# Row maxima of the first group from the query and key halves where they lie

## The diff under test

In group 0, `scores_for_max` reads `qT_h`, `qT_l`, `kT_h` and `kT_l` directly: three multiplies of 32 rows a head, where the four heads of a chunk lie in the four blocks of 32 partitions, instead of one multiply of 96 rows on the stacked copies. The copies of ScalarE, VectorE and GpSimd that stacked for group 0 are gone; twelve transfers stack the queries and twelve the keys of batch 0, from SyncE's queue. They are wanted only by the first score chunk. The keys of batch 1 are computed in two halves, around the transposes of the maxima. The mask transposes go to the head of SyncE's queue, and the loads of x groups 2 and 3 behind the stacking. The second layer norm, the weight sums, the projection weights' split and the statistics of later tiles take other places in their engines' order.

The lines of the declaration of semaphores are left out.

```diff
@@ -376,11 +376,12 @@
 
             def stack_q_first():
 
-                for c in range(CC):
-                    sp.wait_ge(S["act_q"], c + 1)
+
+                sp.wait_ge(S["dve_ql"], CC)
+                for n, part in enumerate((qT_h, qT_l, qT_h)):
                     for i in range(HPC):
-                        sp.dma_start(qst[2 * D:3 * D, HPC * c + i, :], qT_h[D * i:D * (i + 1), c, :])\
-                            .then_inc(S["qst_in0" if c < 2 else "qst_in"], 16)
+                        sp.dma_start(qst[D * n:D * (n + 1), i:HEADS:HPC, :], part[D * i:D * (i + 1), :, :])\
+                            .then_inc(S["qst_in0"], 16)
 
             def stack_q(g):
 
@@ -441,12 +442,14 @@
 
 
             store_mask(0)
+            transpose_mask(0, first=True)
             stack_q_first()
+            sp.dma_start(wp_raw, wproj.rearrange("(k p) n -> p k n", p=P)).then_inc(S["ld_wp"], 16)
+            stack_k(0)
+            stack_max(0)
             load_x0(2)
-            sp.dma_start(wp_raw, wproj.rearrange("(k p) n -> p k n", p=P)).then_inc(S["ld_wp"], 16)
             load_x0(3)
-            transpose_mask(0, first=True)
-            stack_max(0)
+            sp.wait_ge(S["kst_in"], 16 * HPC * 3)
             stack_k(1)
             sp.wait_ge(S["pe_v"], 3)
             load_piece(0)
@@ -585,13 +588,8 @@
             pool.wait_ge(S["ld_mask"], 32)
             nc.gpsimd.tensor_copy(mask_bv[:, :, 0:KEYS], mask_uv[:, 0:GT, :]).then_inc(S["pool_mask"], 1)
             pool.wait_ge(S["pool_mask"], 1)
-            pool.wait_ge(S["dve_kT"], CC)
-            for i in range(HPC):
-
-                pool.wait_ge(S["pool_zero"], 5 + i)
-                nc.gpsimd.tensor_copy(kst[D:2 * D, 0, i:HEADS:HPC, 0:KEYS], kT_h[0][D * i:D * (i + 1), :, :])\
-                    .then_inc(S["pool_zero"], 1)
-            pool.wait_ge(S["pool_zero"], 5 + HPC)
+
+            pool.wait_ge(S["dve_mt"], 1)
             pool.wait_ge(S["ld_bc"], 64)
             bias(0, first=True)
 
@@ -605,7 +603,7 @@
                 outputs_low(g, 1, CC)
                 if first:
                     pool.wait_ge(S["dve_half"], 1)
-                    pool.wait_ge(S["kst_in"], 16 * HPC * 3)
+                    pool.wait_ge(S["kst_in"], 16 * HPC * 6)
                 ternary(g, first)
 
             turn(0, first=True)
@@ -682,9 +680,9 @@
                     nc.scalar.activation(xn[:, t, :], src, ACT.Identity, scale=ln_r[:, bass.ds(GT * g + t, 1)],
                                          bias=ln_nmr[:, bass.ds(GT * g + t, 1)]).then_inc(S["xn"], 1)
 
-            def abs_sums():
-
-                for n in range(8):
+            def abs_sums(first, end):
+
+                for n in range(first, end):
                     act.wait_ge(ld_sum[n % 4], 16 * (n // 4) + 16)
                     nc.scalar.activation(quarters[n], quarters[n], ACT.Abs, accum_out=abs_part[:, n:n + 1])\
                         .then_inc(S["act_sum"], 1)
@@ -738,22 +736,9 @@
 
             def evacuate_q_first():
 
-                def high(c):
+                for c in range(CC):
                     act.wait_ge(S["pe_q"], c + 1)
                     nc.scalar.activation(qT_h[:, c, :], bank[c], ACT.Copy, scale=1.0 / WSCALE).then_inc(S["act_q"], 1)
-
-                def rows(c):
-                    act.wait_ge(S["act_q"], c + 1)
-                    for i in range(HPC):
-                        nc.scalar.copy(qst[0:D, HPC * c + i, :], qT_h[D * i:D * (i + 1), c, :]).then_inc(S["act_qst"], 1)
-
-                for c in range(2):
-                    high(c)
-                    rows(c)
-                high(2)
-                high(3)
-                rows(2)
-                rows(3)
 
 
             smp = Chain(act, S["smp_step"])
@@ -813,22 +798,20 @@
                 .then_inc(ld_wkv[1], 16)
             act.dma_start(bp_bc[:, :], bproj.rearrange("(a n) -> a n", a=1).broadcast_to([P, C])).then_inc(S["ld_bc"], 16)
             load_quarter(0)
-            act.wait_ge(S["dve_kT"], CC)
-            for i in range(HPC):
-                nc.scalar.copy(kst[0:D, 0, i:HEADS:HPC, 0:KEYS], kT_h[0][D * i:D * (i + 1), :, :])\
-                    .then_inc(S["act_qst"], 1)
             for n in range(1, 4):
                 load_quarter(n)
             act.dma_start(g_bc[:, :], ln_g.rearrange("(a n) -> a n", a=1).broadcast_to([P, C])).then_inc(S["ld_bc"], 16)
             act.dma_start(b_bc[:, :], ln_b.rearrange("(a n) -> a n", a=1).broadcast_to([P, C])).then_inc(S["ld_bc"], 16)
             act.dma_start(bits[:, :], c_bits).then_inc(S["ld_bc"], 16)
             evacuate_q_first()
-            abs_sums()
+            abs_sums(0, 5)
+            act.wait_ge(S["ld_wp"], 16)
+            nc.scalar.activation(wp_h, wp_raw, ACT.Copy, scale=WSCALE).then_inc(S["act_wp"], 1)
+            abs_sums(5, 6)
             act.wait_ge(S["dve_lnrest"], 1)
             normalise(1)
-            act.wait_ge(S["ld_wp"], 16)
-            nc.scalar.activation(wp_h, wp_raw, ACT.Copy, scale=WSCALE).then_inc(S["act_wp"], 1)
             for b in range(BATCH):
+                abs_sums(6 + b, 7 + b)
                 act.wait_ge(S["pe_v"], b + 2)
                 nc.scalar.copy(vmain[:, b, :], bank[V_MAIN[b]]).then_inc(S["act_v"], 1)
             group(0, first=True)
@@ -1068,11 +1051,6 @@
                 tt(xnT_l[:, :, cols], bank[X_BANK0[t]].rearrange("p (k n) -> p k n", k=CC), xnT_h[:, :, cols],
                    ALU.subtract).then_inc(S["xn_low"], 1)
             split_k(0)
-            dve.wait_ge(S["dve_kT"], CC)
-            for i in range(HPC):
-                copy(kst[2 * D:3 * D, 0, i:HEADS:HPC, 0:KEYS], kT_l[0][D * i:D * (i + 1), :, :])\
-                    .then_inc(S["dve_ones"], 1)
-
             def abs_totals():
 
                 dve.wait_ge(S["act_sum"], 8)
@@ -1109,9 +1087,6 @@
             def row_maxima(ch, g, first=False):
 
                 for k in range(2 * GT):
-                    if first and k == 2:
-                        ch.wait()
-                        ln_first(ch, GT, GT, GT).then_inc(S["dve_lnrest"], 1)
                     t, cp, quad = max_unit(k, first)
                     dve.wait_ge(S["pe_a"], 8 * g + k + 1)
                     src = quad[:, :].rearrange("p (i n) -> p i n", i=HPC)[:, :, 0:2 * SLOTS]
@@ -1189,14 +1164,14 @@
                     x1_sum(g - 1, 2)
                 maxima_out(g, first)
                 if first:
+                    ch.wait()
+                    ln_first(ch, GT, GT, GT).then_inc(S["dve_lnrest"], 1)
+                    split_k(1)
                     dve.wait_ge(S["pool_zero"], 2)
                     values_rest()
-                    split_k(1)
-                    ln_stats(2 * GT, 2 * GT)
-                    abs_totals()
                     dve.wait_ge(S["act_wp"], 1)
                     stt(wp_l, wp_raw, WSCALE, wp_h, ALU.mult, ALU.subtract).then_inc(S["dve_wp"], 1)
-                    ln_stats(4 * GT, GT)
+                    abs_totals()
                 else:
                     x1_sum(g - 1, 3)
                     dve.wait_ge(S["dve_x1"], GT * g)
@@ -1210,9 +1185,9 @@
                             gammas(ch)
                     head_out(ch, g, c, first)
                     if first and c == 0:
-                        ln_stats(5 * GT, GT)
+                        ln_stats(2 * GT, 3 * GT)
                     if first and c == 1:
-                        ln_stats(6 * GT, 2 * GT)
+                        ln_stats(5 * GT, 3 * GT)
                     if first and c == 2:
                         ln_first(ch, 2 * GT, 6 * GT, 6 * GT).then_inc(S["dve_lnrest"], 1)
                     if c == CC - 1 and not last:
@@ -1234,14 +1209,11 @@
 
             for c in range(CC):
                 q_low(0, (c,))
-                dve.wait_ge(S["dve_ql"], c + 1)
-                for i in range(HPC):
-                    copy(qst[D:2 * D, HPC * c + i, :], qT_l[D * i:D * (i + 1), c, :]).then_inc(S["dve_qst"], 1)
                 if c < 2:
                     c0.mark(ln_stats(GT + 2 * c, 2))
             turn(0, c0, first=True)
 
-            dve.wait_ge(S["kst_in"], 16 * HPC * 3)
+            dve.wait_ge(S["kst_in"], 16 * HPC * 6)
             with dve.Fori(1, GROUPS - 1) as g:
                 ch = Chain(dve, S["dve_step"], (g - 1) * PER)
                 turn(g, ch)
@@ -1548,9 +1520,9 @@
                               ident_f[0:CTXB, 0:CTXB])
                 last.then_inc(S["pe_ctxT"], 1)
 
-            def keys(b):
-
-                for c in range(CC):
+            def keys(b, first=0, end=CC):
+
+                for c in range(first, end):
                     for k in range(CC):
                         last = mm(k_bank(b, c), wkv_s[:, k, c * P:(c + 1) * P], ctxT[:, k, b, :],
                                   start=k == 0, stop=k == CC - 1)
@@ -1592,21 +1564,17 @@
 
                 for k in range(2 * GT):
                     t, cp, quad = max_unit(k, first)
-                    if first and k % GT == 0:
-
```

(42 more changed lines are left out.)

## The computation

```python
q = (x @ Wq).reshape(B, N, H, d).transpose(0, 2, 1, 3)     # x: layer norm of (2, 2048, 512), H = 16, d = 32
kv = (context @ Wkv).reshape(B, M, 2, H, d)                # context: (2, 154, 512)
k = kv[:, :, 0].transpose(0, 2, 1, 3)
v = kv[:, :, 1].transpose(0, 2, 1, 3)
attn = jnp.einsum('bhnd,bhmd->bhnm', q, k) * scale
attn = jnp.where(mask[:, None, :, :], neg, attn)
attn = softmax1(attn)                                      # softmax with one more slot of zero, dropped afterwards
out = jnp.einsum('bhnm,bhmd->bhnd', attn, v)
return out.transpose(0, 2, 1, 3).reshape(B, N, C) @ Wproj + bproj
```

## Baseline

| | us |
|---|---|
| median of 3 runs | 887.08 |
| lowest, highest | 886.46, 888.33 |
| profiled execution, own time | 885.93 |
| its span in the trace | 884.1 |
| busy: TensorE | 770.7 (87%) |
| busy: VectorE | 727.3 (82%) |
| busy: ScalarE | 538.1 (61%) |
| busy: GpSimd | 272.3 (31%) |

### Its profile

How to read it: one execution, slowest core, us unless ns; L and a number is a source line. 1 busy time by engine, 2 the same in 40 slices (tenths; PEclk the granted TensorE clock), 3 DMA queues, 4 the chain that set the end, 5 groups by cost and what they waited for, 6 DMA issues and landing times.

```text
span 884.1 us, 14187 instructions
## 1 busy us (share of the span) xinstructions
PE 770.7 (87%) x4539; PEld 369.5 (42%) x4582; DVE 727.3 (82%) x1746; ACT 538.1 (61%) x737; POOL 272.3 (31%) x222
## 2 busy tenths in 40 slices
PE   5689999999999999999999984169999806999998
PEld 4363353353443533534534321035444303555554
DVE  7668868789789887897897669859999986888885
ACT  3876347536544564385354356158898667888883
POOL 0222357185374563671853435000111100000000
PEclk9889999999999999999999998569999956999999
DMA  9996113213241142042212304637676006399992
GB/s 275 360 358 191 41 26 129 60 66 80 53 128 24 42 129 49 17 138 53 86 54 54 121 1 120 124 114 281 278 289 245 1 1 250 108 326 370 363 361 78
DMA packets 89642, 129.19 MB, mean 146 GB/s; under 512 B 41933, under 2 KB 61261, under 8 KB 84481
## 3 DMA queue, kind: packets, MB, share of 16 engines
q1 hardware_dynamic: 84896, 113.61, 39.3%
q10 hardware_dynamic: 4705, 15.07, 4.8%
HBM read 65.39 MB, written 47.45 MB: 128 GB/s over the span
## 4 chain that ended last, share of the span: by engine, by line
PE 63%; DVE 25%; issue 6%; ACT 3%; DMA 1%; DVEq 0%; POOL 0%; ACTq 0%; POOLq 0%
PE quad L1920 13%; DVE mid L1414 10%; PE quad L1578 9%; PE quad L1697 8%; DVE m_max L1118 5%; PE quad L1666 4%; PE quad L1671 3%; PE quad L1663 3%; PE quad L1675 3%; PE quad L1910 3%; PE quad L1651 3%; PE quad L1641 3%; PE quad L1615 2%; PE quad L1587 2%; PE quad L1620 2%
## 5 line engine op out<-in xcount | busy, mean ns | idle before, releaser
L712 ACT ACTIVATE wmix<-quad 128x512 f32<-128x512 f32 x160 | 82.5, 632 | 125.5 <-PE quad L1651 124.9
L1920 PE MATMUL quad<-wmix,piece 128*128 128x512 bf16 x496 | 113.9, 383 | 1.0 <-issue 0.2
L1841 PE MATMUL quad<-wmix,stage 128*128 128x512 bf16 x501 | 112.8, 383 | 2.2 <-issue 1.5
L1118 DVE TENSOR_REDUCE m_max<-quad 128x8 f32<-128x1240 f32 x64 | 89.7, 1447 | 7.9 <-PE quad L1620 7.8
L563 POOL TENSOR_TENSOR stage<-late,stage 128x512 f16<-128x512 f32 x32 | 45.8, 1431 | 153.2 <-DVE stage L1141 153.2
L1578 PE MATMUL quad<-wmix,stage 128*128 128x512 f16 x384 | 88.4, 385 | 3.8 <-POOL stage L563 2.5
L1697 PE MATMUL quad<-stage,wmix 128*128 128x512 f16 x336 | 75.0, 379 | 0.0
L1841 PEld LDWEIGHTS quad<-wmix,stage 128*128 128x128 bf16 (+1 forms) x512 | 49.4, 99 | 60.1 <-issue 4.1
L1920 PEld LDWEIGHTS quad<-wmix,piece 128*128 128x128 bf16 x512 | 49.4, 99 | 54.5 <-issue 2.5
L973 ACT COPY piece<-quad 128x2048 bf16<-128x2048 bf16 x32 | 59.5, 1860 | 16.2 <-PE quad L1910 15.9
L1615 PE MATMUL quad<-mask_b,mats 128*128 128x310 bf16 x256 | 48.1, 313 | 18.0 <-DVE m_max L1118 7.8
(11 more groups left out here) (278 smaller groups left out, 1541.3 us busy)
## 6 DMA issues: line engine op xcount, KB each, us to landing
stage<-z_spill SPq DMA_DIRECT2D x24, 1024.0 KB, 7.8
z_spill<-qst SPq DMA_DIRECT2D x24, 512.0 KB, 3.0
z_spill<-piece SPq DMA_DIRECT2D x18, 512.0 KB, 2.6
xs<-in_w ACTq DMA_DIRECT2D x8, 1024.0 KB, 9.9
piece<-in_w SPq DMA_DIRECT2D x16, 512.0 KB, 5.4
x_spill<-xs SPq DMA_DIRECT2D x8, 1024.0 KB, 3.9
qst<-x_spill SPq DMA_DIRECT2D x32, 256.0 KB, 7.6
out<-qst SPq DMA_DIRECT2D x32, 256.0 KB, 7.4
```

Of the source, the lines that this page charges most:

```text
L712: nc.scalar.activation(PT[:, c % 2, i, :], bank[i], ACT.Exp, scale=SCALE)\
L1118: nc.vector.tensor_reduce(m_maxv[:, t, :, 2 * cp:2 * cp + 2], src.rearrange("p i (c m) -> p i c m", c=2), AX, ALU.max)\
L1841: last = mm(dst[:, n * GW:(n + 1) * GW], hqT[:, k, bass.ds(P * t, P)], w1T[:, k, j * P:(j + per_bank) * P], start=k == 0, stop=k == CC - 1)
L1920: last = mm(bank[4 + k % 4], q2T[:, k % 2, j, :], w2T[:, j, :], start=j == 0, stop=j == JT - 1)
```

## A guess before measuring

The prediction took TensorE's waits at the start of group 0 as what the change acts on. From 887 us it took 7 for an earlier chunk 0 and added 2 for statistics: 882.0 us, range 875.5 to 888.0.

## Timing with the edit

The kernel now needs 2.0% more time.

The changed kernel takes 902.53 us (median; 901.3 to 909.3) against 886.77 us for the kernel before in the same comparison: a ratio of 1.0199, 95% interval 1.0167 to 1.0230. It is slower by about 16 us, where 882 was forecast. The profiled execution took 902.28 us, with a span of 900.5 us.

The account below looks back on a forecast made before the run.

Parts of the forecast that it names:

- The early start of the maxima: Start of group 0: maxima start near 33 us, end 8 to 12 us earlier; TensorE reaches chunk 0 about 10 us earlier.
- The cost of 24 narrow multiplies: Maxima of group 0: about 2.1 us a unit without overlap, mask included; with overlap VectorE's 1.45 us reduction paces the units.
- Chunk 0 at 66 to 68 us: Group 0's first score chunk: starts then instead of 73.41 us, after wproj and about 12 us of ScalarE work; gain 6 to 7.
- the rival: Group 0: transposes take 17.7 us before stacking, chunk 0 no earlier, statistics cost 3 to 4 us; 890 us; slower: 0.15.
- The statistics: VectorE between group 0's heads' outputs: 24 tiles instead of 12, 7 us more, about half absorbed by idle time; 2 us taken off.
- The later groups: Groups after group 0: they move forward as a whole, with no separate size given.

## Review

### Why the prediction was wrong: the stack moved onto transfers that share busy engines and one queue

**The main cause.** The kernel is 16 us slower (902.53 against 886.77 us) because the stacking of queries and keys went from copies of three engines to transfers, in one queue and in a stretch in which the transfer engines are busy without a gap. With the direct reading of the halves alone the kernel took 883.26 us; with the 24 stacking transfers in place of the copies added to that, in the old order of everything else, 895.37 us. That is 12 us for the transfers by themselves, the largest part of the 19 us between 883.26 and 902.53 us. The other 7 us belong to the rest of the change, in the main the new orders of the engines. With the changed kernel's statistics put back the time was 895.48 us, with its mask transposes behind the stack 896.95 us; the two were not run together, and their gains need not add up. In the run of the changed kernel with 4 MB of other loads left out the twelve query transfers held their queue for 8.7 us instead of 17.9, and the time fell to 887.27 us. All 24 held it for 17.9 us instead of 30.7, so the other queue's loads lengthen the hold. How much of the 12 us is crowding, and how much is the plain length and the later start of 24 transfers in one queue, the runs do not separate.

**The early start of the maxima: right.** Forecast were a start near 33 us, an end of the maxima 8 to 12 us earlier, and TensorE ready for chunk 0 about 10 us earlier. The maxima started at 32.73 us, VectorE ended its last reduction at 45.4 us instead of 59.4, 14 us earlier and better than the range (eight reductions of 1.45 us from 34 us on would have given 46 us), and TensorE was through the values at 63.5 instead of 73.4 us: the 10 us.

**The cost of 24 narrow multiplies: right, at the cheap end.** The bound without any overlap was 24 x 0.065 = 1.56 us a unit; they took 0.58 us, so the four row groups overlap 2.7-fold, and VectorE's reduction paced the units. The Trainium skill, "TensorE: Matmul & The Clock Gate", section "Measured speedup vs the span model", gives 3.07 for four row groups of 32 at 512 columns. This trace, at 154 columns, has 2.7.

**Chunk 0 at 66 to 68 us: the step that failed.** The sum put a gain of 6 to 7 us here, by allowing some 12 us of ScalarE's work after the landing of wproj (the projection weights), which puts that landing at about 55 us. The work was sized well: from the landing to the last value copy it took 13.1 us. The landing was not: wproj was only issued at 54.5 us and came at 70.5 us, 15 us later. The queue was named in the sum, but nothing in it priced how long the stack would hold it, and nothing the 15.9 us that wproj took from issue to landing on busy engines. Before, only one block of 32 rows of the queries went by transfer, 16 transfers of 32 KB, 0.5 MB in all, and those began at 27.1 us, chunk by chunk. After, three blocks go, twelve transfers of 128 KB, 1.5 MB, and they begin at 36.56 us; the twelve key transfers add 0.46 MB. The bytes alone are not the price: 1.46 MB more, at the 350 GB/s that the trace has from 47 to 56 us, would be about 4 us, an estimate. What grew is the hold of the queue: 11.1 us for the sixteen before, 30.7 us for the 24 after (17.9 and 12.8), and 17.9 us (8.7 and 9.2) with 4 MB of other loads left out. In the same stretch ScalarE's queue loads megabytes of weights and x. The two queues share the same throughput: leaving out 4 MB of ScalarE's loads shortened the hold of SyncE's twelve query transfers from 17.9 to 8.7 us. The Trainium skill, "DMA: Bandwidth & Descriptors", section "Issuing engines are not separate DMA queues", says that transfers started by different engines end up on the same 16 transfer engines and interleave. The trace agrees, by these 17.9 and 8.7 us.

**Where the wait sits is not what causes it.** After the change ScalarE is idle for 23.6 us before wproj's split, and the split stands ahead of the value copies that chunk 0 wants. With the split moved behind them the value copies ended at 65.4 us, and the kernel still took 902.42 us: ScalarE now issued its loads of x earlier, the key transfers took 20.7 us instead of 12.8, and chunk 0 started at 82.9 us.

**The transposes: the rival named them, with the wrong mechanism.** The strongest way to the other side was that the mask transposes hold the queue for 17.7 us. They held it for 2.5 us. But with them behind the stack the kernel took 896.95 us, 5 to 6 us less. Why is not shown. In the changed kernel there are 3 us (44 to 47 us) in which the transfer engines are 0.32 busy and move 107 GB/s, although the ninth of the twelve query transfers is being issued nearly all that time (from 43.92 us, for 3.15 us), and with the transposes behind, the same stretch is full, at 361 GB/s. But it is also full, at 388 GB/s, in the run that kept the transposes ahead and put only the statistics back. So the transposes ahead do not by themselves empty the engines. What goes with their place is the hold: the twelve query transfers took 14.3 to 17.9 us in the three runs with all loads and the transposes ahead, 9.1 and 9.4 us in the two with them behind, where the key transfers then took 16 to 17 us.

**The clock: a term that was missing.** TensorE did almost nothing from 63.5 to 80.7 us, and restarts at 1.2 GHz, a granted clock of 0.50 where it had 1.00 in the kernel before. The four multiplies of chunk 0 on the stacked operands take 1.91 us instead of 1.03. Chunk 0's are 10.0 us late (84.45 against 74.47 us), chunk 1 is 12.3 us late (89.44 against 77.13): 2.3 us of the loss. It takes back small gains too: with the direct reading alone, chunk 0 began 3.55 us early after a wait of 4.3 us, ran at a granted clock of 0.50, and chunk 1 began only 0.95 us early.

**The statistics: right in kind, 2 us put in, about 3.5 measured.** The 24 tiles of statistics between the heads' outputs take 14.4 us instead of 7.3. From chunk 1 of group 0 to the third unit of group 1 the changed kernel needs 46.0 us, the kernel before 42.4, and with the statistics put back 42.6. The run with 4 MB left out fits this: its chunk 1 began 1.4 us earlier than in the kernel before (75.75 against 77.13 us), and it still took 2 us longer (887.27 against 885.35 us), with the moved statistics kept.

**The later groups: right.** The third unit of group 1 starts 16.0 us late (135.48 against 119.53 us), and the span is 16.4 us longer: what is won or lost in group 0 stays to the end.

The account by the traces: 10.0 us until chunk 0's multiplies, 2.3 us of half clock behind them, 3.6 us of statistics, together 15.9 of 16.4 us.

### What to carry to other kernels

Before a copy between partitions is given to a transfer, look at how busy the transfer engines are in that very stretch, over all queues, and put two terms into the sum: how long the queue is held for all the new transfers, and how late everything issued behind them lands. The bytes divided by the rate gave a third of the loss here, and an issue time read from a smaller transfer at another moment says little. A long idle time before one instruction shows where a queue's lateness arrives: take the wait away in a run before believing that its removal gains anything. Reading operands where they lie, in four row groups, is cheap, and its gain, 2 us here, can be had while the engines go on stacking for the later use.

### What the runs showed of the hardware beyond the question

- 24 multiplies of 32 rows and 154 columns, in four row groups and into four banks, take 0.58 us at the full clock, about as long as eight of 96 rows and 155 columns (0.70 us in the row of the kernel before, which counts the tail of the last one).
- The same two mask transposes held the queue for 17.7 us in the kernel before, behind sixteen stacking transfers and three loads of 1 MB, and for 2.5 us at the head of the queue. With them behind the stack the kernel was 5 to 6 us faster all the same.
- Twelve transfers of 128 KB held their queue for 14.3 to 17.9 us behind the two transposes, for 8.7 us there with 4 MB of the other queue's loads left out, and for 9.1 and 9.4 us with all loads and the transposes behind them.
- After a wait of 4.3 us TensorE restarted at a granted clock of 0.50, and that took back 2.6 of 3.55 us won.
- VectorE's steps on 128 x 4 elements, 0.16 us each otherwise, took 1.1 to 1.2 us while GpSimd added 128 x 512 tiles (50.1 to 54.9 us of the changed kernel; GpSimd from 49.96 to 54.90 us).
